# First summing layer of a graph network: VectorE's compares read the row of numbers from SBUF instead of PSUM

### What is the reference?

```python
def _gcn_conv(x, src, dst, W, b):
    h = x @ W.T
    ...                                    # self-loops, deg = edges per destination
    dinv = jnp.where(deg > 0, jax.lax.rsqrt(deg), 0.0)
    norm = dinv[src_a] * dinv[dst_a]
    msg = h[src_a] * norm[:, None]
    out = jax.ops.segment_sum(msg, dst_a, num_segments=n)
    return out + b

h = relu(_gcn_conv(x, src, dst, W1, b1))   # first summing layer
out = _gcn_conv(h, src, dst, W2, b2)       # second summing layer
x = _layernorm(x + out)
...                                        # third layer: segment_max over edges, two linear maps
```

### What does the change do?

Once, before the layer's turns, VectorE copies the row of 294 bf16 numbers from PSUM to a part of the buffer `rows` that this layer does not use, and waits for the copy. Both compares then read the copy in SBUF. Everything else stays.

```diff
@@ -474,6 +474,7 @@
+        iota_s = rows[:, 3, :, :].rearrange("p c f -> p (c f)").bitcast(BF16)[:, 0:CELLS]
         build = [b[:, h, 0:CELLS] for b, h in ((bank_c, 0), (bank_c, 1))]
 
         iota = bank_d[:, 0, :].bitcast(BF16)[:, 0:CELLS]
@@ -1471,6 +1472,8 @@
                     if k == 0:
                         dve.wait_ge(iota_spread, 1)
+                        nc.vector.tensor_copy(iota_s, iota).then_inc(iota_spread, 1)
+                        dve.wait_ge(iota_spread, 2)
@@ -1517,9 +1520,9 @@
                         for j in range(DENSE_CH):
                             c = base + (POOL_CH + j)
                             wait(dve, built[k], i * DENSE_CH + j - 3)
-                            nc.vector.tensor_scalar(hot_low[:, j % 4, :], iota[:, MID:MID + P], low_t[:, bass.ds(c, 1)],
+                            nc.vector.tensor_scalar(hot_low[:, j % 4, :], iota_s[:, MID:MID + P], low_t[:, bass.ds(c, 1)],
                                                     None, ALU.is_equal)
-                            nc.vector.tensor_scalar(hot_cell[:, j % 4, 0:CELLS], iota, cell_t[:, bass.ds(c, 1)],
+                            nc.vector.tensor_scalar(hot_cell[:, j % 4, 0:CELLS], iota_s, cell_t[:, bass.ds(c, 1)],
                                                     None, ALU.is_equal).then_inc(hot_ready[k], 1)
```

### What does the profiler show before the change?

The page is one execution under the profiler, slowest core; times in us unless marked ns, Lnnn a source line. Parts: engine busy times, 40 slices in busy tenths (PEclk is TensorE's granted clock), DMA queues, the critical chain, the costliest instruction groups (busy, mean ns, idle before and its releaser), DMA issues.

```text
span 3623.1 us, 79374 instructions
## 1 busy us (share of the span) xinstructions
PE 3141.1 (87%) x22288; PEld 2263.3 (62%) x22288; DVE 2230.1 (62%) x6415; ACT 1317.4 (36%) x3403; POOL 2524.6 (70%) x2661
## 2 busy tenths in 40 slices
PE   3299999999589999976999999999999999999983
PEld 1188888888489898975555555555555555555543
DVE  5688888887500000028677777777777777777767
ACT  5366666665200000004333333333333333333330
POOL 4556666665577777774777777777777777777765
PEclk9999999999699999988999999999999999999995
DMA  7345544554456565652555555555555555555552
GB/s 202 102 161 176 175 166 162 169 175 168 138 184 213 185 215 186 212 157 64 142 146 146 147 145 146 146 148 146 149 144 146 147 145 145 148 144 147 145 136 71
DMA packets 291048, 560.67 MB, mean 155 GB/s; under 512 B 65717, under 2 KB 178610, under 8 KB 282978
## 3 DMA queue, kind: packets, MB, share of 16 engines
q1 hardware_dynamic: 204082, 376.46, 31.3%
q0 software_dynamic: 86832, 182.82, 20.4%
HBM read 344.93 MB, written 214.10 MB: 154 GB/s over the span
## 4 chain that ended last, share of the span: by engine, by line
PE 63%; DMA 10%; issue 9%; POOL 7%; DVE 7%; ACT 3%; DVEq 1%; ACTq 0%; POOLq 0%; SPq 0%
PE bank_d L1166 24%; PE bank_a L1053 12%; PE bank_a L1028 10%; DMA got<-table,idx_win 6%; POOL got L743 6%; PE bank_d L1041 6%; PE bank_c L1075 4%; PE bank_b L1134 3%; PE bank_a L1142 2%; ACT got L901 2%; PE bank_c L1142 2%; DMA region<-dst_rows,head_idx 1%; DVE region L1522 1%; POOL got L735 1%; PE bank_b L1067 1%
## 5 line engine op out<-in xcount | busy, mean ns | idle before, releaser
L743 POOL DMA_INDIRECT got<-table,idx_win x1452 | 1373.1, 946 | 482.2 <-issue 364.2
L1166 PE MATMUL bank_d<-region 128*128 128x512 bf16 x5880 | 1354.6, 384 | 0.0
L743 POOL DMA_INDIRECT got<-table,idx_turn x992 | 944.2, 952 | 462.8 <-issue 330.1
L1166 PEld LDWEIGHTS bank_d<-region 128*128 128x128 bf16 x5880 | 582.8, 99 | 633.5 <-issue 28.0
L1585 DVE TENSOR_SCALAR region<-bank_d 128x512 bf16<-128x512 bf16 x1960 | 704.0, 412 | 54.6 <-PE bank_d L1166 35.8
L901 ACT ACTIVATE got<-got,wgt_t 128x128 f32<-128x128 f32 x1452 | 463.7, 390 | 299.7 <-DMA got<-table,idx_win 298.3
L895 ACT COPY rows<-bank_b 128x512 f32<-128x512 f32 x403 | 235.9, 585 | 832.7 <-PE bank_b L1134 827.7
L1596 DVE TENSOR_TENSOR_SCAN scan<-mask,scan,bank_a 128x512 f32<-128x512 bf16 x241 | 308.1, 1278 | 190.8 <-PE bank_a L1142 190.5
L1522 DVE TENSOR_SCALAR region<-bank_d,cell_t 128x294 bf16<-128x294 bf16 x1116 | 403.0, 361 | 0.0
L1075 PE MATMUL bank_c<-region 128*128 128x294 bf16 x1116 | 328.3, 295 | 60.9 <-DVE region L1522 59.3
L1482 DVE TENSOR_TENSOR_SCAN scan<-region,scan,bank_d 128x96 f32<-128x96 bf16 x60 | 24.8, 414 | 551.3 <-PE bank_d L1041 549.9
(11 more groups left out here) (190 smaller groups left out, 3099.6 us busy)
## 6 DMA issues: line engine op xcount, KB each, us to landing
scan_rows<-rows SPq DMA_DIRECT2D x403, 256.0 KB
mask<-max_mask SPq DMA_DIRECT2D x363, 128.0 KB
kept_counts<-region SPq DMA_DIRECT2D x16, 2646.0 KB
region<-kept_counts SPq DMA_DIRECT2D x16, 2646.0 KB
kept_counts<-xin SPq DMA_DIRECT2D x15, 2646.0 KB
xin<-kept_counts SPq DMA_DIRECT2D x15, 2646.0 KB
got<-table,idx_win POOLq DMA_INDIRECT x1452
got<-table,idx_turn POOLq DMA_INDIRECT x992
```

Of the source, the lines that this page charges most:

```text
L743: nc.gpsimd.indirect_dma_start(got[:, s, c, :], None, table[k][:, :], bass.IndirectOffsetOnAxis(ap=window[:, c:c + 1], axis=0))\
L1166: a = nc.tensor.matmul(pick_bank, parts[:, n, t, :], hot_src[:, t % HOTS, :], start=(t == 0 and n == 0), stop=(t == TILES - 1 and n == 2))
```

### How long did it take before?

| | |
|---|---|
| time before, median of 3 runs | 3627.4 us (3625.31 to 3628.32) |
| the profiled execution's own time | 3624.86 us |
| its span, first to last instruction | 3623.1 us |
| first summing layer's compares, first to last start | 121.1 to 887.4 us |
| 400 to 500 us: PE busy | 96.52 us |
| 400 to 500 us: VectorE busy | 82.14 us |
| 400 to 500 us: ScalarE busy | 62.89 us |
| 400 to 500 us: GpSimd busy | 62.33 us |
| mean granted TensorE clock, whole span | 0.949 |

### Did it help?

About level: a run takes 0.36% less time than it did.

| | before | after |
|---|---|---|
| time, median of 9 runs each | 3625.31 us (3620.09 to 3628.32) | 3612.77 us (3609.54 to 3617.67) |
| ratio after/before, 95% interval | | 0.9964 (0.9955 to 0.9972) |
| span of the profiled execution | 3623.1 us | 3610.2 us |
| last wide compare of the first layer starts | 887.4 us | 870.1 us |

The kernel became 0.36% faster, 12.5 us by the medians, against 3613 us predicted.

The account below looks back on a forecast made before the run. TensorE was taken to bound the first summing layer. 13 us from 15 pairs of turns and perhaps 2 us from the first turn, with under 1 us for the copy, summed to 14 us less: 3613 us, range 3603 to 3629.

Parts of the forecast that it names:

- That TensorE bounds the layer, so that faster compares return only what it waits for: First summing layer: TensorE is the bound; faster compares return at most its 59.3 us of waiting for the second compare.
- That the stall behind the loop jump stays: VectorE's loop jump, once in two turns: costs 2.63 us, TensorE stands 0.94 us behind it, hardly shortened by faster compares.
- The price of a compare from SBUF: First layer's two compares: 282 and 243 ns estimated from SBUF, about 0.11 us less per chunk.
- 0.9 us per pair of turns, 0.4 behind the scans of one turn and 0.5 in the other: First layer's loop: TensorE takes time back only where it starves, 0.9 us per pair, 13 us in 15 pairs.
- The first term: First layer's loop: about 0.4 us returned behind the scans in one turn of each pair.
- the second stall: Other turn of each pair in the first layer's loop: about 0.5 us returned where TensorE starves.
- 2 us from the first turn: First turn, where VectorE alternates with ScalarE for the table's digits: returns perhaps 2 us more.
- That all of it reaches the end: Whole kernel: the 14 us summed in the first summing layer count in full toward the predicted 3613 us.
- the predicted 14 us: First summing layer: 13 us in 15 pairs, perhaps 2 us from the first turn, copy costing under 1 us.
- The rival, that SBUF reads collide with GpSimd's gather issues: First layer's compares: 0.1 us more per chunk puts VectorE behind TensorE, about 3660 us; chance of slower 0.14.

### Why was the prediction nearly right, and where its reasons were not?

**The main cause.** Two things made the kernel 12.5 us faster, and they nearly add up. VectorE's compares are shorter when they read bf16 from SBUF (medians 361 to 294 ns and 276 to 254 ns): with that alone, the copy made by ScalarE so that VectorE's program stays as it was, the time fell by 0.22% (interval 0.13% to 0.31%), some 8 us. And the copy and its wait, which stand in VectorE's program ahead of the loop, help by being there, as one scan in the loop then starts 0.36 us sooner: with them in place but both compares back in PSUM the time fell by 0.11% (0.02% to 0.20%), some 4 us. Both together gave 0.36%. The times alone put the second effect barely clear of nothing; the loop shows it more plainly. A pair of turns, the loop's body, took 47.28 us before, 46.75 with the faster compares alone, 46.93 with the added instructions alone and 46.32 with both.

**That TensorE bounds the layer, so that faster compares return only what it waits for: right.** Summed over the layer the compares' durations fell by 66 us (712.7 to 646.6), and the layer became 17.3 us shorter. Over 22 turns TensorE's idle time behind the wide compare (294 columns) fell from 20.5 to 12.6 us, while VectorE's wait for a free buffer grew from 44.8 to 89.5 us: it runs ahead until its four buffers are full. The waits, before and then after (us in total, times, longest):

```profile
PE bank_c L1075 <- DVE region L1522: 20.5, 32, 1.1
```

```profile
PE bank_c L1076 <- DVE region L1525: 12.6, 22, 1.2
```

**That the stall behind the loop jump stays: right.** It was 10.9 us in 11 pairs before and 10.5 us after. It is most of what TensorE still waits in these turns, so little is left for faster compares to return: compares cut short, still from PSUM, whose means of 292 and 258 ns lie below the 313 and 268 ns after the change, gave a pair of 46.32 us too.

**The price of a compare from SBUF: right within 12 ns for the median, too low for the mean.** Estimated were 282 and 243 ns. The medians came out at 294 and 254 ns, the means at 313 and 268, as GpSimd lengthens some compares (below). So a chunk's two compares became 58 ns shorter in the mean, and not 0.11 us. Where VectorE does not wait, a pair of compares starts after as little as 0.37 us instead of 0.47. Between the two widths an element costs (361 - 276)/166 = 0.51 ns from PSUM and (294 - 254)/166 = 0.24 ns from SBUF. The Trainium skill, page "VectorE: DVE Perf Modes", section "Why PSUM operands drop a tier", says that any operand in PSUM caps an operation at the mode 2x_1P (two elements at a time), a tier below what it can reach within SBUF; the trace agrees, with 0.51 against 0.24 ns. That the rate is what counts, and not leaving PSUM, was shown by an f32 copy in SBUF: compares of 281 and 369 ns, and no gain (ratio 1.0001, 0.9992 to 1.001).

**0.9 us per pair of turns, 0.4 behind the scans of one turn and 0.5 in the other: the sum right (0.96), its terms not.** The step that failed is that faster compares end the stall in the second turn of a pair. That stall, 0.46 us, came from a scan that VectorE started 0.48 us after the products it waits for, and that starts 0.12 us after them once a few instructions stand ahead of the loop. With the faster compares but VectorE's program unmoved, the stall stayed at 0.38 us and the pair became 0.53 us shorter; with the added instructions but the old compares the stall was down to 0.10 us, and the pair 0.35 us shorter. The first term was too large: the stall behind the scans after the loop jump fell from 4.6 to 2.1 us in 11 pairs, 0.2 us a pair and not 0.4. And a term was missing: 0.25 us a pair came off TensorE's busy time (499.55 to 496.81 us in 11 pairs). That these errors cancel is luck. The prediction could not have priced the second stall from the diff; it could have seen in the trace that the scan starts 0.48 us late in the second turn, and asked why.

**2 us from the first turn: about right.** The first scan, early in the second turn, starts at 176.0 us instead of 178.0; 0.5 us of that is that the first compare itself starts earlier. Up to the first loop jump, six turns in, it was 5.5 us: 3.3 us with only the faster compares, 2.0 us with only the added instructions.

**That all of it reaches the end: it did not, in the profiles.** The layer ended 17.3 us earlier; 3.8 us were gone again by the third layer's first gather, in steps that the change does not touch. These steps took between 104.6 and 108.9 us in eight profiles, in no order by what was changed, which is a spread as large as the smaller of the two effects. So the profiled kernel's gain in the layer was larger than the predicted 14 us, and a part was lost behind the layer. That the total came so close to the forecast is partly luck.

**The rival, that SBUF reads collide with GpSimd's gather issues: real, but no price of it shows in the loop.** The end of a gather's issue can lengthen one compare by about 0.2 us. In the timeline after the change:

```profile
574.95 0.94 POOL L744 DMA_INDIRECT got<-table,idx_turn  x1 [0.30 <-issue]
...
575.47 0.49 DVE L1525 TENSOR_SCALAR region<-rows,cell_t 128x294 bf16<-128x294 bf16 x1
575.88 0.12 DVE L1523 TENSOR_SCALAR region<-rows,low_t 128x128 bf16<-128x128 bf16 x1
...
576.20 0.94 POOL L744 DMA_INDIRECT got<-table,idx_turn  x1 [0.30 <-issue]
...
576.71 0.49 DVE L1525 TENSOR_SCALAR region<-rows,cell_t 128x294 bf16<-128x294 bf16 x1
```

Both long compares begin about 0.5 us into a gather's issue and end 0.07 us after it. All 118 wide compares that took over 394 ns end so, 0.06 to 0.10 us after the end of an issue, while the 366 that lay wholly inside an issue took at most 297 ns. So what holds a compare up is the last 0.2 us or so of an issue. From PSUM, in the kernel before, no wide compare took over 366 ns. The Trainium skill, page "SBUF — State Buffer", section "Who interferes with whom", says that VectorE in its two-port modes contends with GpSimd, that whoever issues first has the shared ports for its whole instruction, and that the other is fully blocked. The trace agrees that a compare which is caught waits until the issue is over, by some 0.2 us; it differs in that the rest of the issue's 0.94 us blocked nothing. With compares cut short, still from PSUM, of which none took over 303 ns, a pair of turns was no shorter (46.32 us), so VectorE's slack takes the collisions. GpSimd's issues kept their 944 ns in the median.

**What stays open.** That the few instructions ahead of the loop decide over the late scan is shown in both directions. By what means was not shown. The delay lies in VectorE: its own wait for the products ends 0.08 us after them in every round of all eight kernels, and then the scan starts 0.04 us later where it is prompt and 0.40 us later where it is late, with no instruction of the trace in between. One more thing in the traces moves with it. Transfers of 8 KB on a DMA queue that the page lists as "instruction" recur about five times in each pair of turns, and one follows this scan: 1.57 to 1.60 us after the scan's start in all 11 rounds of both kernels with the late scan, 0.20 to 0.66 us after it in all rounds of the six with the prompt one. That fits a loop that lies otherwise to the blocks in which instructions are fetched; that a fetch holds the scan up was not shown, and no other places of the loop were run.

### What carries over to other kernels?

When the engine behind is the bound, price a faster feeder by the bound engine's stalls one by one, and ask of each what would still be there if the feeder were infinitely fast: here about 1 us a pair behind a loop jump stayed. An effect of a third of a per cent can come in part from added instructions alone: run the change with its extra instructions and without its effect, and the effect with the engine's program unmoved, before the gain is put down to the idea. Keeping a small constant that many compares read in SBUF as bf16 paid here, some 8 us, with a queue of buffers that absorbs the collisions with GpSimd.

### What did the hardware show that was not expected?

- A few instructions ahead of a loop of two turns changed the start of one scan in it by 0.36 us, every time round, and the kernel by 0.11%.
- VectorE's jump back in the loop costs it 2.6 to 3.1 us, in every kernel here, and the four buffers ahead hide all but about 1 us of it from TensorE.
- A short compare costs about as much fixed time from SBUF as from PSUM: 294 - 0.24 * 294 = 223 ns against 361 - 0.51 * 294 = 211 ns. Only the part that grows with the columns was halved.
- A compare from SBUF that GpSimd's gather issue catches ends 0.06 to 0.10 us after the issue (118 of 118 long ones); 366 that lay wholly inside an issue of 0.94 us were not lengthened (at most 297 ns).
